# Adding layer 2's bias to the projected rows by a matmul in layer 1, and scaling layer 2's normalised rows on ScalarE

### What is the reference?

```python
def gat_conv(x, src, dst, W, att_src, att_dst, bias, n_nodes):
    h = (x @ W).reshape(n_nodes, Hh, Cc)
    a_src = (h * att_src).sum(-1)
    a_dst = (h * att_dst).sum(-1)
    alpha = leaky_relu(a_src[src] + a_dst[dst])
    m = jax.ops.segment_max(alpha, dst, num_segments=n_nodes)
    e = jnp.exp(alpha - m[dst])
    denom = jax.ops.segment_sum(e, dst, num_segments=n_nodes)
    w = e / jnp.clip(denom, 1e-16)[dst]
    out = jax.ops.segment_sum(w[:, :, None] * h[src], dst, num_segments=n_nodes)
    return out.reshape(n_nodes, Hh * Cc) + bias
...
h1 = jax.nn.relu(gat_conv(_layernorm(x), src, dst, W1, att_src1, att_dst1, b1, n))
x = x + gat_conv(h1, src, dst, W2, att_src2, att_dst2, b2, n)
xn = (x - mean(x)) / sqrt(var(x) + 1e-5)
x = x + ffn(xn)
```

### Which lines change?

The bias of layer 2 is loaded once more as one row, shift2 (264 wide, zeros in the last 8). In layer 1 a third matmul of one row (ones x shift2) is accumulated into each block's projection, so layer 2's table holds rows with the bias in them, and layer 2's addition of the bias to the residual rows goes away. In layer 2 the ownership column and the normalised rows are written by ScalarE in three instructions (copy; mean - x into h1; h1 times the negated root), after a new semaphore norm_ok; VectorE's seed of the root is negative, and its norm_step 0 waits for feat_ok of the block before.

```diff
@@ -45,6 +45,7 @@
 SLOPE = 0.2
 LN_EPS = 1e-5
 RSQRT_MAGIC = float(0x5F3759DF)
+MINUS_RSQRT = RSQRT_MAGIC - float(1 << 31)
 TOP_K = 2
 STARTS_AT = 19
 LIST_AT = 16
@@ -170,6 +171,7 @@
         chunk_base = sb("chunk_base", [P, 2, NC])
         row_iota = sb("row_iota", [P, 1])
         bias = [sb("bias1", [P, D]), sb("bias2", [P, D])]
+        shift2 = sb("shift2", [1, HWX])
         gamma_b, beta_b = sb("gamma_b", [NBLK, D]), sb("beta_b", [NBLK, D])


@@ -335,7 +337,7 @@
             d = {n: sem(f"{n}_l{l}") for n in (
                 "onehot_done", "wide_ok", "hs_ok", "sum_ok", "onehot_ok", "st_done", "st_copied", "expand_done", "ends_ok", "rows_done",
                 "carry_ok", "back_done", "logit_ok", "exp_ok", "prod_ok", "main_done", "acc_read", "sarg_ok", "sexp_ok",
-                "feat_ok", "ft_done", "ft_copied", "hh_done", "hh_copied", "epi_done")}
+                "feat_ok", "ft_done", "ft_copied", "hh_done", "hh_copied", "epi_done", "norm_ok")}
             for n in ("src_ok", "dst_ok", "xres_ok", "stored", "stored2"):
                 d[n] = [sem(f"{n}_l{l}_{q}") for q in range(2)]
             for n in ("gathered", "self_ok"):
@@ -367,7 +369,7 @@
         xparts = x.rearrange("(g p j) d -> p g j d", p=NBLK, j=TB)
         tabparts = tables[0][0:N].rearrange("(g p j) d -> p g j d", p=NBLK, j=TB)
         SETUP_LOADS = 16 * (2 + 4)
-        LATE_LOADS = 16 * (4 + 2)
+        LATE_LOADS = 16 * (4 + 3)

         def rsqrt(ch, eps_var, n, r, ri):

@@ -405,12 +407,14 @@
                 load_x(1)
                 sp.dma_start(dst_i[:, 0:EC], dst.rearrange("(p k) -> p k", p=ER)).then_inc(s_dst, 16)
                 sp.dma_start(src_i, src.rearrange("(p k) -> p k", p=ER)).then_inc(s_dst, 16)
-                sp.wait_ge(s_edge, 1)
+                sp.wait_ge(s_edge, 2)
                 sp.dma_start(dst_i[0:ER - 1, EC:EC + 1], dst[EC:E].rearrange("(p k) -> p k", p=ER - 1)[:, 0:1]).then_inc(s_dst, 16)
                 load_x(2)
                 load_x(3)
                 for dst_t, v, n in ((bias[0], b1, P), (bias[1], b2, P), (gamma_b, gamma, NBLK), (beta_b, beta, NBLK)):
                     sp.dma_start(dst_t[:], v.partition_broadcast(n)).then_inc(s_late, 16)
+                sp.wait_ge(s_edge, 2)
+                sp.dma_start(shift2[:, 0:D], b2.rearrange("(a n) -> a n", a=1)).then_inc(s_late, 16)
                 sp.dma_start(wr_sb[:], Wr.rearrange("(t p) n -> p t n", p=P)).then_inc(s_late, 16)
                 sp.dma_start(rt[:, 0, :], br.rearrange("(a n) -> a n", a=1)).then_inc(s_late, 16)

@@ -600,6 +604,7 @@
             ch = Chain(pool, None)
             nc.gpsimd.memset(ident[:], 0.0).then_inc(s_const, 1)
             nc.gpsimd.memset(dst_i[:, EC:EC + 1], N).then_inc(s_edge, 1)
+            nc.gpsimd.memset(shift2[:], 0.0).then_inc(s_edge, 1)
             nc.gpsimd.memset(hself[2][:], 0.0).then_inc(s_zero, 1)
             nc.gpsimd.iota(node_iota[:], [[1, P]], base=0, channel_multiplier=0, allow_small_or_imprecise_dtypes=True).then_inc(s_const, 1)
             nc.gpsimd.iota(block_base[:], [[NBLK, NB]], base=0, channel_multiplier=0, allow_small_or_imprecise_dtypes=True).then_inc(s_const, 1)
@@ -698,6 +703,7 @@
             fit = pe.value_load(fits_i[0:1, 0:1], min_val=0, max_val=1)

             with pe.If(fit > 0):
+                pe.wait_ge(s_late, LATE_LOADS)
                 for l in range(2):
                     s = L[l]
                     pe.wait_ge(h_copied, NB)
@@ -748,8 +754,8 @@
                         if not (isinstance(b, int) and b == 0):
                             pe.wait_ge(s["hh_copied"], b)
                         for t in range(KT):
-                            m = pe.matmul(p_h[:, 0:HWX], hT[q][:, t, :], wext[1][:, t, :], start=(t == 0), stop=(t == KT - 1))
-                        m.then_inc(s["hh_done"], 1)
+                            pe.matmul(p_h[:, 0:HWX], hT[q][:, t, :], wext[1][:, t, :], start=(t == 0), stop=False)
+                        pe.matmul(p_h[:, 0:HWX], ones[:, :], shift2[:, :], start=False, stop=True).then_inc(s["hh_done"], 1)

                     def run_rows(b, q, s=s):

@@ -993,6 +999,13 @@
                             act.wait_ge(tab_st[1], 16 * NT)
                         nc.scalar.copy(hout_p[q][:, 0, :], p_h[:, 0:HWX]).then_inc(s["hh_copied"], 1)

+                    def normed(b, q, s=s):
+
+                        act.wait_ge(s["norm_ok"], b + 1)
+                        nc.scalar.copy(owned[q][:], chunk_base[:, 1, bass.ds(b, 1)])
+                        ch.link(nc.scalar.activation(h1[:], x1[q][:], ACT.Identity, bias=mv_p[:, 0, 0:1], scale=-1.0))
+                        nc.scalar.activation(xn2[q][:], h1[:], ACT.Copy, scale=rs_p[:, 0, 0:1]).then_inc(s["feat_ok"], 1)
+
                     def own_exp(b, third, r, s=s):
                         act.wait_ge(s["sarg_ok"], b + 1)
                         ch.link(nc.scalar.activation(self_s[:, 3, :], self_s[:, 2, :], ACT.Exp))
@@ -1021,8 +1034,11 @@
                             relu(b - 1)
                         if not last:
                             widen(b + 1, 1 - q)
-                        if l == 0 and not first:
-                            features(b - 1, *before)
+                        if not first:
+                            if l == 0:
+                                features(b - 1, *before)
+                            else:
+                                normed(b - 1, 1 - q)
                     copy_onehots(0, 0, range(NGROUPS_ST))
                     widen(0, 0)
                     ch.steps(NC, 3, 3, agg_block, unroll=6)
@@ -1035,6 +1051,7 @@
                         projected(*ends[1])
                     else:
                         features(*ends[0])
+                        normed(NC - 1, (NC - 1) % 2)
                         features(*ends[1])
             with act.Else():
                 for l in range(2):
@@ -1289,7 +1306,7 @@
             def by_head(h):
                 return slice(h * C, (h + 1) * C)

-            def norm_step(i, x1_q, n):
+            def norm_step(i, x1_q, n, seed=RSQRT_MAGIC):

                 v, y, t = rs_p[0:n, 1, 0:1], rs_p[0:n, 0, 0:1], rs_p[0:n, 2, 0:1]
                 if i == 0:
@@ -1300,7 +1317,7 @@
                     return ch.do(vec.tensor_scalar(v, mv_p[0:n, 0, 1:2], LN_EPS, None, ALU.add))
                 if i == 2:
                     link(vec.tensor_scalar(rs_ip[0:n, 0, 0:1], v.bitcast(I32), 1, None, ALU.logical_shift_right))
-                    return ch.do(vec.tensor_scalar(y.bitcast(I32), rs_ip[0:n, 0, 0:1], -1.0, RSQRT_MAGIC, ALU.mult, ALU.add))
+                    return ch.do(vec.tensor_scalar(y.bitcast(I32), rs_ip[0:n, 0, 0:1], -1.0, seed, ALU.mult, ALU.add))
                 if i in (3, 5, 7):
                     return ch.do(vec.tensor_scalar(t, y, y, v, ALU.mult, ALU.mult))
                 link(vec.tensor_scalar(t, t, -0.5, 1.5, ALU.mult, ALU.add))
@@ -1376,11 +1393,9 @@
                         c = ch.do(vec.reciprocal(den, den))
                         if l == 1:
                             dve.wait_ge(s["xres_ok"][q], half * 16 + 16)
-                            c2 = ch.do(vec.tensor_tensor(xres[q][:], xres[q][:], bias[1][:], ALU.add))
                             if not (isinstance(b, int) and b < 2):
                                 dve.wait_ge(s["stored"][q], half * 32 + 16)
                                 dve.wait_ge(s["ft_done"], b - 1)
-                            ch.after(c2)
                         ch.after(c1)
                         dve.sem_inc(s["acc_read"], 1)
                         ch.after(c)
@@ -1395,9 +1410,10 @@
                             link(m)
                         dve.sem_inc(s["epi_done"], 1)

-                    def norm_apply(b, q, s=s):
-                        vec.tensor_copy(owned[q][:], chunk_base[:, 1, bass.ds(b, 1)])
-                        vec.tensor_scalar(xn2[q][:], x1[q][:], mv_p[:, 0, 0:1], rs_p[:, 0, 0:1], ALU.subtract, ALU.mult).then_inc(s["feat_ok"], 1)
+                    def own_norm(i, b, q, s=s):
+                        if i == 0 and not (isinstance(b, int) and b == 0):
+                            dve.wait_ge(s["feat_ok"], b)
+                        return norm_step(i, x1[q][:], P, MINUS_RSQRT)

                     def agg_block(b, half, q, third, r, s=s, l=l):
                         g = G[r]
@@ -1524,11 +1540,11 @@
                             if l == 1 and later:
                                 if count:
                                     ch.after(count)
-                                count = norm_step(i, x1[p][:], P)
+                                count = own_norm(i, b - 1, p)
                         if l == 1 and later:
                             ch.after(count)
-                            ch.after(norm_step(8, x1[p][:], P))
-                            norm_apply(b - 1, p)
+                            ch.after(own_norm(8, b - 1, p))
+                            dve.sem_inc(s["norm_ok"], 1)

                         if more:
```

(4 more changed lines are left out.)

### What does the profiler show before the change?

The page is one execution under the profiler, slowest core; times in us unless marked ns, Lnnn a source line. Parts: engine busy times, 40 slices in busy tenths (PEclk is TensorE's granted clock), DMA queues, the critical chain, the costliest instruction groups (busy, mean ns, idle before and its releaser), DMA issues.

```text
span 4991.9 us, 103646 instructions
## 1 busy us (share of the span) xinstructions
PE 3744.9 (75%) x26265; PEld 2950.3 (59%) x26265; DVE 3985.4 (80%) x19447; ACT 1614.7 (32%) x3330; POOL 3082.8 (62%) x3252
## 2 busy tenths in 40 slices
PE   6577777777777777775777777777677777779999
PEld 5455555555555555554555555555555555569998
DVE  7577777777777777776888888888888888967777
ACT  5433333333333333332222222222222222234444
POOL 0377777777777777766777777777777777600000
PEclk9788888888888888886777777777777677789999
DMA  5444444444444444444555555555555555533332
GB/s 172 123 124 124 123 124 122 125 124 122 124 124 122 124 124 123 124 111 112 141 146 138 139 141 139 142 138 142 138 140 140 134 141 139 135 91 85 96 94 75
DMA packets 400115, 629.75 MB, mean 126 GB/s; under 512 B 132895, under 2 KB 290065, under 8 KB 399757
## 3 DMA queue, kind: packets, MB, share of 16 engines
q0 software_dynamic: 155520, 438.15, 33.8%
q1 hardware_dynamic: 244253, 188.51, 13.5%
HBM read 541.28 MB, written 85.22 MB: 126 GB/s over the span
## 4 chain that ended last, share of the span: by engine, by line
DVE 25%; PE 22%; issue 22%; POOL 20%; DMA 7%; ACT 3%; DVEq 1%; SPq 0%; ACTq 0%; POOLq 0%
POOL G L632 20%; PE p_acc L791 7%; DMA G<-table,src_w 6%; PE p_acc L879 3%; PE p_st L875 3%; DVE G L1523 2%; DVE onehot_b L1321 2%; ACT hs L1002 2%; DVE x L1391 2%; DVE rs L1305 2%; PE p_st L718 2%; PE p_rows L758 2%; PE p_xt L879 1%; PE p_h L879 1%; DVE rB L1414 1%
## 5 line engine op out<-in xcount | busy, mean ns | idle before, releaser
L632 POOL DMA_INDIRECT G<-table,src_w x3240 | 3081.2, 951 | 1270.8 <-issue 1115.9
L791 PE MATMUL p_acc<-G,onehot 128*128 128x265 f32 x6480 | 2098.5, 485 | 161.2 <-DVE G L1523 159.1
L791 PEld LDWEIGHTS p_acc<-G,onehot 128*128 128x128 f32 x6480 | 1527.7, 245 | 518.4 <-DVE G L1523 163.5
L1523 DVE TENSOR_TENSOR G<-G,p_h 128x512 f32<-128x512 f32 x1728 | 1049.9, 645 | 16.7 <-DVE x L1391 10.9
L1321 DVE TENSOR_SCALAR onehot_b<-node_iota_b,dloc 128x128 bf16<-128x128 bf16 x3240 | 724.4, 270 | 0.1
L985 ACT COPY hT<-p_xt 128x256 f32<-128x256 f32 x216 | 80.4, 372 | 1870.3 <-PE p_xt L742 1870.3
L718 PE MATMUL p_st<-ident_b,onehot_b 128*128 128x128 bf16 x3240 | 313.2, 251 | 469.7 <-DVE onehot_b L1321 469.6
L718 PEld LDWEIGHTS p_st<-ident_b,onehot_b 128*128 128x128 bf16 x3240 | 224.4, 112 | 582.4 <-issue 319.3
L961 ACT COPY onehotT<-p_st 128x1024 bf16<-128x1024 bf16 (+1 forms) x432 | 412.0, 954 | 376.4 <-PE p_st L718 369.5
L729 PE MATMUL p_expand<-parts_q,onehotT 128*128 128x8 bf16 x9720 | 327.6, 169 | 249.1 <-ACT onehotT L961 248.8
L729 PEld LDWEIGHTS p_expand<-parts_q,onehotT 128*128 128x128 bf16 x9720 | 303.6, 103 | 273.2 <-ACT onehotT L961 268.3
(11 more groups left out here) (284 smaller groups left out, 6197.8 us busy)
## 6 DMA issues: line engine op xcount, KB each, us to landing
G<-table,src_w POOLq DMA_INDIRECT x3240
hself<-table SPq DMA_DIRECT2D x216, 132.0 KB, 2.2
table<-hout SPq DMA_DIRECT2D x108, 132.0 KB, 1.9
x_d<-x SPq DMA_DIRECT2D x108, 128.0 KB, 2.6
xn_d<-xn SPq DMA_DIRECT2D x108, 128.0 KB, 3.0
xT_d<-hT SPq DMA_DIRECT2D x108, 128.0 KB
xres<-in_x SPq DMA_DIRECT2D x107, 128.0 KB, 2.5
G<-xT_d SPq DMA_DIRECT2D x25, 500.0 KB, 6.6
```

What stands on the lines that cost most here:

```text
L632: pool.indirect_dma_start(out=G[r][:, t, 0:HWX], out_offset=None, in_=tables[l], in_offset=bass.IndirectOffsetOnAxis(ap=src_w[q][:, t:t + ...
L791: m = pe.matmul(p_acc[q][:, 0:GW], onehot[q][:, t, :], G[r][:, t, :], start=(t == 0), stop=(t == T - 1))
L1523: vec.tensor_tensor(hv, hv, p_weight[:, t0:t1, :].unsqueeze(3).to_broadcast([P, t1 - t0, HEADS, C]), ALU.mult).then_inc(s["prod_ok"], 1)
```

### What were the times without the change?

| what | value |
|---|---|
| time, median of 3 runs (lowest to highest) | 4984.45 us (4982.64 to 4987.95) |
| profiled execution: its own time, its span | 4993.79 us, 4991.9 us |
| busy in the span: TensorE, VectorE, ScalarE, GpSimd | 75%, 80%, 32%, 62% |
| 1000 to 2300 us (layer 1): VectorE, ScalarE, GpSimd busy; gathers issued | 964.97, 415.66, 958.43 us; 1010 |
| 2600 to 4200 us (layer 2): VectorE, ScalarE, GpSimd busy; gathers issued | 1406.01, 437.25, 1174.95 us; 1236 |
| granted TensorE clock in these two stretches | 0.81, 0.73 |

### Faster or slower?

The kernel now needs 1.0% less time.

The kernel takes 4933.38 us (median of 4 runs, 4932.06 to 4933.98) against 4983.55 us before (4982.51 to 4987.95): 50.2 us less, a ratio of 0.9897 with a 95% interval of 0.9880 to 0.9914. The profiled execution after took 4932.06 us, with a span of 4930.2 us.

A forecast was written before the change was run, and what follows sets the result against it. Layer 2 was taken to be bound by GpSimd's gathers and VectorE's chain, almost tied. Removing GpSimd's loss, 0.67 x 108 = 72 us at most, about 62 us expected, gave 4922 us (4903 to 4960).

The forecast's parts named there:

- nearly tie: Layer 2: GpSimd's gathers need at least 18.75 us per block of 15, and VectorE's own chain takes about as long.
- the loop's turn: Layer 2: VectorE sits about 3.2 us once per six-block round, apparently its loop's turn; GpSimd then waits some 4 us.
- The floor: Layer 2: about 4.8 us a round off VectorE against 4.0 us GpSimd loses, so GpSimd's gathers set the pace.
- 0.67 us a block: Layer 2: GpSimd's 1236 gathers are 1545 us of work in 1600 us; the other 55 us are mostly waits for p_acc.
- some of the waits would stay: Layer 2: at most 72 us can be won, but about 62 us is expected, as some lumps of waiting stay.
- what was taken off VectorE: Layer 2: bias addition (0.40 us, with the sum's wait) and normalisation (0.40 us) go, about 0.8 us a block.
- The carrying of the loss over all 108 blocks: Layer 2: GpSimd's loss of 0.67 us a block, times 108 blocks, allows at most 72 us of gain.
- The forecast's way to a slower kernel: Layer 2: ScalarE's in-order wait for norm_ok delays the next block; 0.3 us a block beyond savings gives about 5016 us.
- The matmul added in layer 1: Layer 1: costs TensorE about 0.39 us a block while it waits for VectorE; nothing of it should show.

### Why was the prediction right, and which term was too large?

**What bounds layer 2.** The forecast said that GpSimd's gathers and VectorE's chain nearly tie, that VectorE loses time once in each round (one pass through its loop, six blocks), and that GpSimd then waits for the sums. That was right and is the main cause: before, a round took VectorE 116.9 us, while GpSimd needs 113.1 us for the 90 gathers of six blocks (1.257 us each where it waits for nothing). The change shortened VectorE's plain block (one that neither ends at the loop's turn nor follows it) from 18.74 to 18.07 us on average, and a round now takes both engines 113.1 us. Before, 15 gathers of layer 2 came 1.6 to 6.6 us after the one before them; now none does, and the kernel takes 4933.4 us in place of 4983.6. With two additions that nobody reads put back on VectorE, behind all its signals to the other engines, the kernel took 4979.7 us against 4984.1 before: what counts is the length of VectorE's block, not that any signal comes earlier.

**The loop's turn.** That the stand of 3.2 us before every sixth block, in which VectorE waits for nothing that the profile shows, is the turn of VectorE's loop was a guess, and it held: with twelve blocks in a round of VectorE's loop and nothing else changed, the old kernel stood 7 times instead of 16 and took 4954.4 us, 34 us less. The Trainium skill (Runtime: NRT & Kernel Launch, Instruction fetch mechanics) says that a taken branch to code that isn't in the window fetched so far has to wait for it to be fetched. The stands agree with that as far as they go, 2.8 to 3.7 us each at the turns and none elsewhere; the trace has no record of a fetch, so it isn't shown that the time goes there and not to something else at the turn.

**The floor.** GpSimd was forecast to become the floor, and it did. With two of the three Newton rounds of the root left out on top, some 1.0 us a block, VectorE waited 2.0 us for gathers in nearly every block, and the kernel took 4925.5 us, only 8 us less than the 4933.4 of the changed kernel.

**Where the size was off, and where luck helped.** The forecast counted 55 us of GpSimd's time in 1600 us as lost, 0.67 us a block, made that 72 us over 108 blocks, expected 62 us of it because some of the waits would stay, and subtracted them from the median of before. 50.2 us were measured. Three of its terms are to be judged.

First, the 0.67 us counted every gather at 1.25 us. In the changed kernel, where GpSimd waits for nothing, 1619 intervals take 2034.9 us, 1.257 us each. At that price the same sum gives 46 us in the 1600, and 61 us over 108 blocks. And none of the late gathers stayed. So 62 us is a ceiling 11 us too high less 10 us for waits that did not remain: that it comes so near to the difference of the traces, 61.7 us, is luck.

Second, the rows came from an execution of 4993.8 us, and what they gave was taken from the median, 4984. That is most of the 12 us by which the forecast went too far. Outside the stretch from VectorE's first block of layer 2 to its last, the seven traces of this case agree within 2.6 us (2909.9 to 2912.5 us), so by estimate the 10 us lie in layer 2; no trace of a shorter execution of the old kernel is there to show it.

Third, what was taken off VectorE: 0.8 us a block were forecast, 4.8 us a round. A plain block lost 0.67 us and a round 3.75 us (116.86 to 113.11). The bias addition has 0.40 us of its own and a wait of 0.32 us behind it; 0.48 us of them went (num to x, 1.14 to 0.66), and alone it brought 34 us. The normalisation alone brought 11 us: end to start it had cost VectorE 0.54 us a block, of which 0.24 us stayed as the wait for its own last root step, and at the loop's turn it had run within the stand, which grew by about as much as was taken out (3.2 to 3.9 us). The smaller saving just reached the floor, so it cost at most the 8 us that a still shorter chain brought.

The carrying of the loss over all 108 blocks was right, though GpSimd had no long wait until block 23 (counted from 0). Up to there VectorE fell behind, from 2.8 to some 19 us after its block's last gather, until the three buffers were full. That lag shows in no wait of GpSimd and comes due at the end of the layer: VectorE began its last block 14.5 us after the last gather, and now begins it 3.2 us after. The late gathers alone make 51.6 us of the trace's 63.8 us in layer 2; that this number is near to the 50.2 us measured is chance, since it belongs to the longer execution.

**The forecast's way to a slower kernel** didn't come about. It was that ScalarE, waiting for the root, would hold back the next block's copies and exponentials. In a block of the changed kernel ScalarE waits 6.3 us for VectorE's signal, needs 1.1 us for the three instructions, and is done 3 us before TensorE turns the rows. The matmul added in layer 1 takes 0.44 us (0.39 was forecast), and layer 1's gathers take 2031.2 us, against 2030.7.

### What carries over to other kernels?

Where two engines nearly tie, the gain is bounded by the slower one's round against the faster one's: here 116.9 against 113.1 us. The other engine's waits show only a part of it. While buffers still fill, the slower engine's lag shows in no wait and comes due at the end of the stage, 11 us here. Look whether the execution that was traced is as long as the median from which the forecast subtracts; here it was 10 us longer. An instruction taken off the end of an engine's block is worth the time from the result before it to the next block's first instruction, less the wait that remains, not its own duration. Look for a stand that returns with the unrolling of a loop; it can cost more than the instructions that one shaves.

### What was unexpected of the hardware?

The turn of VectorE's loop costs 2.8 to 3.7 us in the kernel before, and no less when the body is twice as long (2.8 to 3.4 us). Instructions issued just before the turn were free here, because the stand covers them: from the last root step to the next block it took 3.80 us with the normalisation of 0.40 us between them and 3.87 us without it, and 3.59 us with two additions of 0.40 us put there and 3.57 us without them.

GpSimd's interval from gather to gather isn't quite fixed: 1.257 us on average in the changed kernel and 1.253 us with six small VectorE instructions a block fewer, with no wait in either. Between the two, the time that GpSimd is busy with a gather differs (0.952 and 0.948 us), not the 0.30 us to the next one. Over the seven traces it lies between 1.253 and 1.260 us, the late gathers left out. No run tells why.
